# One group of rows per Gelu pass beside the scans, and a final step at every piece

**Trace summary.** How to read it: one execution, slowest core, us unless ns; L and a number is a source line. 1 busy time by engine, 2 the same in 40 slices (tenths; PEclk the granted TensorE clock), 3 DMA queues, 4 the chain that set the end, 5 groups by cost and what they waited for, 6 DMA issues and landing times. The chain is left out here.

```text
span 1171.5 us, 15569 instructions
## 1 busy us (share of the span) xinstructions
PE 1023.2 (87%) x4732; PEld 825.7 (70%) x4732; DVE 657.3 (56%) x1150; ACT 642.7 (55%) x1240; POOL 673.1 (57%) x658
## 2 busy tenths in 40 slices
PE   7677497877967968988989899999999999999994
PEld 4323175656745646767768788889999999998883
DVE  7898999899998897987985414000110000001044
ACT  5776778887686786776683342323333333332343
POOL 0755967769489988689785237643333333333223
PEclk9798598888987988999989999999999999999997
DMA  6610110202002007142452279398999988885162
GB/s 197 243 36 1 36 36 19 72 1 90 1 18 73 2 19 247 41 108 73 128 170 69 82 230 260 61 277 227 336 352 330 302 272 274 274 266 159 21 195 96
DMA packets 142276, 166.84 MB, mean 142 GB/s; under 512 B 26456, under 2 KB 127088, under 8 KB 142048
## 3 DMA queue, kind: packets, MB, share of 16 engines
q1 hardware_dynamic: 126512, 147.12, 38.6%
q0 software_dynamic: 15680, 18.72, 8.3%
HBM read 139.46 MB, written 26.77 MB: 142 GB/s over the span
## 5 line engine op out<-in xcount | busy, mean ns | idle before, releaser
L1929 POOL TENSOR_TENSOR Ssum<-Ssum,S 128x512 f32<-128x512 f32 x217 | 274.2, 1296 | 71.6 <-DVE S L1470 70.5
L1243 PE MATMUL psum<-w,hT 128*128 128x256 f32 x1136 | 252.0, 379 | 1.7 <-DVE y L1620 1.4
L1243 PEld LDWEIGHTS psum<-w,hT 128*128 128x128 f32 x1136 | 213.6, 190 | 30.6 <-DVE y L1620 1.7
L1979 POOL DMA_INDIRECT acc_d<-y,ID x71 | 113.4, 1597 | 209.3 <-ACT y L1826 104.5
L1210 PE MATMUL psum<-XT,w 128*128 128x256 f32 x800 | 182.0, 384 | 8.4 <-issue 3.3
L1771 ACT ACTIVATE A<-dts,nea 128x512 f32<-128x512 f32 x245 | 167.7, 718 | 30.2 <-DVE S L1470 24.2
L1210 PEld LDWEIGHTS psum<-XT,w 128*128 128x128 f32 x800 | 152.7, 192 | 33.0 <-issue 5.6
L1431 DVE TENSOR_TENSOR psum<-us,psum 128x512 f32<-128x512 f32 x234 | 149.3, 683 | 33.9 <-PE psum L1116 33.6
L1470 DVE TENSOR_TENSOR_SCAN S<-A,carry,psum 128x512 f32<-128x512 f32 x120 | 148.1, 1263 | 0.0
L1826 ACT ACTIVATE y<-psum,ID 128x256 f32<-128x256 f32 x71 | 29.8, 470 | 211.5 <-DVE psum L1605 211.5
L1243 PE MATMUL psum<-s,hT 128*128 128x256 f32 x512 | 132.9, 414 | 6.5 <-ACT hT L1832 6.5
(11 more groups left out here) (185 smaller groups left out, 1264.2 us busy)
## 6 DMA issues: line engine op xcount, KB each, us to landing
w<-W SPq DMA_DIRECT2D x92, 1024.0 KB, 7.1
bb<-b SPq DMA_DIRECT2D x46, 128.0 KB, 8.1
xnb<-x SPq DMA_DIRECT2D x16, 256.0 KB, 3.0
Xr<-x SPq DMA_DIRECT2D x16, 256.0 KB, 4.5
x_d<-gb SPq DMA_DIRECT2D x8, 512.0 KB, 2.9
xn_d<-nb SPq DMA_DIRECT2D x8, 512.0 KB, 3.1
X<-x_d SPq DMA_DIRECT2D x16, 256.0 KB, 8.6
ACC<-acc_d SPq DMA_DIRECT2D x16, 256.0 KB, 5.4
```

The lines of the kernel that those rows point to most:

```text
L1243: t = eng.matmul(bank(g)[:, 256 * k:256 * k + 256], hT[n % 2][:, f, 128 * k:128 * k + 128], w[:, f, :], start=f == 0, stop=f == 7)
L1929: eng.tensor_tensor(to, to, of, ALU.add).then_inc(nsum, 1)
L1979: eng.indirect_dma_start(acc_d, bass.IndirectOffsetOnAxis(ap=ID[:, col, 1:2].bitcast(u32), axis=0), y[n % NY][:, k, :], None, compute_op=A ...
```

**Old kernel.**

- time, median of 3: 1173.02 us
- the profiled execution, its own time: 1173.32 us
- its span in the trace: 1171.5 us
- mean granted clock of TensorE: 0.926
- TensorE matmul busy: 1023.2 us (87%)
- TensorE weight load busy: 825.7 us (70%)
- VectorE busy: 657.3 us (56%)
- ScalarE busy: 642.7 us (55%)
- GpSimd busy: 673.1 us (57%)
- Gelu steps beside the scans (line 1832), Gelu table loads for them: 18, 9

**Task.**

```python
# first layer, on the normalised x
xc, z = split(x @ W_in.T);  xs = silu(conv3(xc));  dt, Bp, Cp = split(xs @ W_x.T)
dt = softplus(dt @ W_dt.T + b_dt) + 1e-05
A = exp(-exp(A_log) * dt);  Bx = Bp * dt * xs
s = A_t * s + Bx_t          # over time; ssum = s.sum(-1)
out = ((Cp @ W_C.T) * ssum + D_param * xs) @ W_out.T * silu(z)
# second layer, on the normalised x
probs = softmax(x @ gate_w.T);  top_w, sel = top_k(probs, 2), weights made to sum to 1
out  = sum over the two experts of top_w * (gelu(x @ W1[e] + b1[e]) @ W2[e] + b2[e])
out += gelu(x @ sW1 + sb1) @ sW2 + sb2          # shared expert; gelu is the exact one
```

**Patch.**

`pairs` now takes one group at a time. Each group has its own `gelu` step with the Exp table loaded back behind it, and the down pieces of a group stand in the plan behind the up pieces of the next. Where no next group is to be had, `REST` empty calls stand ahead of the down pieces. While there is a shared group to take, tiles and shared groups alternate. The calls of `beside` for each chunk, once tiles are listed, go from 58 to 46; before that they stay at 26. In the last loop a step of `finishing` may stand at every piece, not at every second one.

```diff
@@ -25,6 +25,7 @@
 AHEAD = 8
+REST = 4
 NA, NS = 9, 8
 NY = 2
 FIRST_POST, LAST_POST, FIRST_PREP, LAST_PREP = 0, 27, -3, 27
@@ -450,34 +451,44 @@
 
     def pairs():
 
+        def pick():
+
+            tile = ready(taken[0]) and ROUTED[taken[0]][0] == "t"
+            if tile and (not waiting_s or alternate[0]):
+                alternate[0] = False
+                group = ROUTED[taken[0]]
+                taken[0] += 1
+                yield from turn(taken[0] - 1)
+                return take(group)
+            if waiting_s:
+                alternate[0] = True
+                return take(waiting_s.pop(0))
+            return None
+
+        alternate = [True]
+        behind, n = None, None
         while True:
-            two = []
-            for _ in range(2):
-                tile = ready(taken[0]) and ROUTED[taken[0]][0] == "t"
-                if tile and (not waiting_s or two):
-                    two.append(take(ROUTED[taken[0]]))
-                    taken[0] += 1
-                    yield from turn(taken[0] - 1)
+            if n is None and not ended[0]:
+                n = yield from pick()
+            if n is None:
+                if behind is not None:
+                    for _ in range(REST):
+                        yield
+                    yield from down(behind, False)
+                    behind = None
+                elif ended[0]:
+                    return
+                else:
                     yield
-                    yield
-                elif waiting_s:
-                    two.append(take(waiting_s.pop(0)))
-                else:
-                    break
-                yield from up(two[-1], False)
-            if not two:
-                if ended[0]:
-                    return
-                yield
                 continue
-            for n in two:
-                say("gelu", n, n == two[-1])
-            for _ in range(4):
-                yield
-            for n in two:
-                yield from down(n, False)
-            if ended[0]:
-                return
+            yield from up(n, False)
+            say("gelu", n, True)
+            following = None
+            if not ended[0]:
+                following = yield from pick()
+            if behind is not None:
+                yield from down(behind, False)
+            behind, n = n, following
 
     ended, past, summed = [False], [False], set()
 
@@ -563,7 +574,7 @@
             part(routing, 1)
             if i:
 
-                calls = 58 if listed[0] else 26
+                calls = 46 if listed[0] else 26
                 part(beside, calls * (k + 1) // 32 - calls * k // 32)
         part(behind, 99)
     last = post(NC - 1)
@@ -601,7 +612,7 @@
         tick()
         chunk, whole = divmod(done, 2)
 
-        if n >= 2 and n % 2 and (whole or chunk < LATE or ("s", chunk, int(chunk < NC - 1)) in summed):
+        if n >= 2 and (whole or chunk < LATE or ("s", chunk, int(chunk < NC - 1)) in summed):
             part(final, 1)
             done += 1
```

**Predicted.** VectorE's scans set the pace up to about 500 us, TensorE as tight in the last two chunks, then TensorE's expert groups, then a tail. 1173 + 3 - 2 - 7 = 1167 us, 8 times in 10 between 1155 and 1179.

**Outcome.** Run time stayed within half a per cent, down by 0.19%.

The kernel after takes 1171.07 us (median of 22 runs, 1169.40 to 1173.06) against 1173.03 us before (22 runs, 1171.37 to 1175.88). The ratio is 0.9981, with a 95% interval of 0.9974 to 0.9987: 2.0 us less, where 6 us less had been forecast.

What follows compares the result with a forecast made beforehand.

Steps and rivals of the forecast that it cites:

- The tail: Behind TensorE's last matmul: with a final step at every piece, the last half's statistics start near 1155.5 us; 8 us, counted 7.
- The fear that ScalarE would hold back evacuations: In the tail: a few evacuations held back for normalisations that wait for loads, so 7 us counted, not 8.
- The loads: Beside the scans: about 10 more Gelu passes, two 1.28 us loads each, some 26 us on ScalarE; 3 us charged.
- The charge: On the scans: 3 us for the added loads, as ScalarE has room and VectorE waits mainly for TensorE.
- The buffer: Beside the scans: up to nine decays made ahead should mostly cover a pass holding ScalarE some 4.4 us.
- VectorE waits mainly for TensorE: In the scans: given with ScalarE's room as ground for charging only 3 us.
- The order of the pieces: Last two chunks beside the scans: the pipelined order should close a few idle stretches; 2 us back.
- The number of groups: Beside the scans: 19 groups in 19 passes, before 18 in 9; one more group gains little by itself.
- The way by which the forecast would have ended slower: In the scans: loads delay decays and evacuations, over half of 26 us arrives; 1181 us. Slower by over 0.2%: 0.22.

**Why the total was missed: a gain in the tail, and table loads that were not hidden.**

The kernel became faster by 2.0 us (ratio 0.9981, 0.9974 to 0.9987). The forecast was 6 us faster, 1167 us; the measured 1171.07 us lies inside the range that was given, 1155 to 1179, but the gain is a third of the one forecast.

The main cause of the measured outcome: the final steps at every piece gain 8.7 us, and the new plan beside the scans gives back about 6 of them, because it doubles the table loads of ScalarE from 18 to 36 (nine more pairs, Gelu and back to Exp). The parts, each a difference of runs:

| part | measured by | us |
|---|---|---|
| final steps at every piece | that line alone changed in the old kernel, 1173.7 to 1164.9 | -8.7 |
| 18 more table loads, 23.1 us | all 36 loads out of the new kernel (Identity for Gelu) gives 30.5 us; all 18 out of the old plan with the new final steps 16.7 us | +13.8 |
| the new plan without loads | both with the new final steps: old plan 1148.2, new plan 1140.6 | -7.6 |
| sum (both together measured -2.0) | | -2.5 |

The sum is no check of the parts: each run between the old kernel and the new one stands in it once with plus and once with minus. The loads' part is worth 13.8 us by this way of taking them out; put in back to back they cost 18.6 us.

**The tail: right.** The forecast read that the last chunks' statistics stood behind the last matmul only by their place in the plan, and took off 7 us. Alone the line is worth 8.7 us (ratio 0.9925, 0.9909 to 0.9941); between the traces of before and after the time behind the last matmul falls by 7.8 us. The fear that ScalarE would hold back evacuations for normalisations cost nothing visible: with this line alone the last matmul ends at 1155.8 us, 1.1 us later than before.

**The loads: the step that failed.** The forecast put 26 us more on ScalarE, saw it 77% busy, took the up to nine decays made ahead as a buffer, and charged 3 us. The work was near enough: 23.1 us of loads. The charge was not: 13.8 us in the new plan, 18.6 us where the added loads stood back to back with the others (1192.3 us). The buffer was a true one, since VectorE's waits show none for a decay. But decays are not all that ScalarE makes. It also evacuates TensorE's results, makes the SiLU that later matmuls read, and normalises rows that GpSimd adds up and VectorE then takes statistics of. So a burst on ScalarE reaches VectorE by way of TensorE and by way of GpSimd, and the 3 us were charged for neither.

In the new kernel it came by TensorE. The scans need its spreads, short matmuls (line 1116 before, 1127 after) that stand in its order behind matmuls on results of ScalarE. With the loads left out, TensorE's waits for ScalarE up to the last scan fell from 49.9 to 29.3 us, VectorE's wait for the spreads from 36.2 to 16.0 us, and the last scan started 27.6 us earlier. Where the old kernel got the added loads back to back, the last scan started 18.6 us later: the wait for the spreads grew from 33.6 to 39.9 us, and the wait for GpSimd's sums from 4.6 to 15.6 us. The forecast named the first wait ("VectorE waits mainly for TensorE") and took it as a sign that ScalarE had room. It was one of the ways by which ScalarE's delay arrived.

The Trainium skill, "ScalarE: Activation LUTs", section "Rules for kernel authors", advises to do all the functions of one table set before switching to another. The runs agree: 60% to 81% of the length of the loads that were added or left out was in the time.

**The order of the pieces: right in sign, too small.** The forecast gave 2 us back for the pipelined order, and thought of idle stretches in the last two chunks. Without loads the new plan is worth 7.6 us, and it is not shown in which stretches. With them its first worth is that it breaks one long burst into short ones. With the loads doubled and back to back the kernel took 1192.3 us; with only each Gelu step moved to stand behind its own group's up pieces, 1181.3 us; with the whole new plan and the old tail, 1177.5 us. Up to 4.2 us of the first of these steps may be TensorE's waits for a Gelu, which that move also took away.

**The number of groups: wrong, and of little weight.** The forecast counted 19 groups in 19 passes, from calls; it is 18 in 18. Counted in the plans, 132 up and down pieces stand ahead of the last scan, not 134 as before, and the last scan starts 2.5 us later. Together with the two pieces, at some 1.7 us each by TensorE's rows, that is 6 us; the last matmul moved by 4.9 us. This is worked out, and no run changes the number of groups by itself.

The way by which the forecast would have ended slower, over half of the loads' time reaching the scans, was right about the share, 60%, but it gave delayed decays as one reason, and no wait for a decay shows. It came out faster still because the plan and the tail gained more than was forecast for them, 7.6 and 8.7 us.

**What to carry to other kernels.**

An engine that is 77% busy has less room than its idle share says if other engines, each working in its own order, wait for its results: price a burst by what stands right behind it in its own order, and follow everyone who waits for that, here TensorE and GpSimd, up to the engine that sets the pace. A buffer of one product (here the decays) protects that product only. Where a function's table must be exchanged in such a place, leave out exchanges first and keep the bursts short and apart next; and try the two halves of a change alone, since here one line of it was worth four times the whole.

**What the runs showed of the hardware.**

A table load took 1283 ns each time, the activation behind it started 1.29 us after the load's start, and no drain showed around it. A pass of 128x2048 through the activation took 1911 ns with Gelu and 1912 ns with Identity, so the price of the function lay wholly in its loads. At one place TensorE, after 4.2 us of waiting for ScalarE, ran the next four matmuls in 3.75 us, at a granted clock of 0.55 to 0.59; after 1.0 us of waiting the same four took 1.95 us. There the delay from another engine cost it more than the wait.
